# Two transformer layers on eight cores: an operand widened from 2 to 128 rows, warming products, an early normalisation, a load's place, and new instruction orders

## The chip, the cores and the metric

One Trainium2 chip (trn2), all 8 cores. Each core works on its own 2 of the 16 batches and writes its own part of the output; nothing is exchanged. The time of a run is the device time of the slowest core, in microseconds (us).

## The reference

For each batch b: x is 128 tokens by 128 features, the context is 128 by 128, tau is a number per batch, and delta is a number per context token. Two layers run one after the other, each an attention and a mixture of 8 experts:

```python
# per layer
h  = layernorm(x)
q, k, v = h @ Wq.T + bq, ctx @ Wk.T + bk, ctx @ Wv.T + bv     # 16 heads of 8
s  = (q.k per head) * tau[b] + delta[b, key];  a = softmax(s / sqrt(8))
x  = x + (a @ v) @ Wo.T + bo
h  = layernorm(x)
g  = top-2 gates of the 8 experts (h @ Wg)
x  = x + sum_e g[e] * (act(h @ W1[e] + b1[e]) @ W2[e] + b2[e])  # act: relu, then gelu
```

All 8 experts are computed for every token, and the gates of those not picked are 0.

## The kernel before

All tiles are 128 partitions high; everything is float32 but the warming products. The residual x of both batches stays in `early_sb` as X. Pieces of work have names that all engines share, and in them the last numbers are the layer, the batch and a part:

- `shift` (L323): delta, placed into the rows that the keys need, as a product of `shifts_sb` with itself. The tile has 2 rows (L169): delta and ones, and the matrix that says where they go. ScalarE copies the result to `shift_tile` (L468). `rows` (L327) spreads the biases of the output projection and of the second router over all partitions in the same way, from the same tile.
- `key0` and `key1` (L333, L340): keys of layer 0 by batch and halves, and of layer 1. VectorE's `keys` (L581) and `late_keys` (L592) add bias and shift.
- `xT1` (L354): transpose of the normalised x, copied by ScalarE's `turned` (L478). `q` (L360) in two halves, read by ScalarE (`queries`, L486) and VectorE (`queries`, L633).
- `A` (L371): 16 heads' scores, as 16 products with 32 rows. VectorE takes four maxima (L645, 128x512). `mT` (L379) transposes them, VectorE adds them to the queries (`queries_with_maxima`, L652), and `B` (L386) makes the scores again with the maxima taken off, for ScalarE's exponentials (L500).
- `PV` (L395), four parts, copied by VectorE and ScalarE (`heads`, L658 and L505); `pT` (L401), four transposes; `denominators` and `softmax_end` (L665, L670); `oT` (L405) and `turned_heads` (L677); `wo` (L409) and `add_to_stream` (L684).
- `xT2` (L354) and ScalarE's `stream` (L510), `lg` (L415) with the 13 or 16 small VectorE steps of `router`, `H` (L432) with ScalarE's `hidden_units` (L524), `Y` (L439) with VectorE's `weigh` (L759), `gT` and `gb` (L419, L424).
- `fill` (L319): warming products, 128x128 by 256 columns in bf16 on a tile of zeros, whose result nobody reads. `fill:15,7,0` is 15 of them into bank 7.

Layernorm is `statistics` (L604), `aggregate` (L608), `guard_variance` (L612) on VectorE, a power on GpSimd (L286), and `normalise` (L616) on VectorE again.

The order is written out by hand for each engine: `ORDER` for TensorE, and a list of calls for ScalarE, VectorE and GpSimd. An engine takes its pieces in this order and waits at each for the semaphores that it needs; so one late piece holds all behind it. Eight PSUM banks of 512 columns are shared: batch 1 uses banks 0 to 3, batch 0 banks 4 to 7, and a piece waits until the earlier use of its bank has been read. `H` alternates between two of them, and batch 0's second one (bank 5) holds `key1:2` and `key1:3` before. The layer-1 ScalarE order has three table loads by hand (`load_table`, L533), between gelu and exponential.

Loads: the SP queue issues x of batch 0 (64 KB, `in_first`), then x of batch 1 with tau and the biases (74.5 KB, `in_early`), then the unit matrix with layer 0's query weights (128 KB, `in_ident`), then the rest. ScalarE's queue issues the context with layer 0's key weights and then `shifts`. GpSimd starts with memsets (L293 to L300), and its powers come behind them.

## Time and profile before

| | |
|---|---|
| median of 3 runs (range) | 110.33 us (109.74 to 110.44) |
| the profiled execution's own time | 109.71 us |
| its span, slowest core | 107.9 us |
| spans of the 8 cores | 106.4 to 107.9 us |
| TensorE busy | 102.8 us (95%) |
| VectorE, ScalarE, GpSimd busy | 60.2, 61.2, 11.3 us |

The span runs from the first to the last instruction of a core; what lies around it is 109.71 - 107.9 = 1.8 us. TensorE's products are pipelined, so a busy TensorE is not one at its peak, and its warming products count as busy too.

### The profile page before, as it was taken

Reading aid. Unit: us, or ns where it says so; the run is one execution under the profiler, and the core shown is the slowest. Engines: PE = TensorE matmul, PEld = TensorE weight load, DVE = VectorE, ACT = ScalarE, POOL = GpSimd, SP = SyncE. Lnnn points to the kernel's source line nnn. Section 1 sums busy time; section 2 is a strip of 40 time slices with the busy share of each in tenths; the row PEclk is TensorE's granted clock in tenths of the full one; section 3 lists DMA queues with packets and bytes.
Section 4 is the critical chain, followed back from the end, with each engine's and each line's share of the span. In section 5 each row is a group of like instructions: output and inputs, shape, how many; then the busy total and the mean of one; then the engine's idle time right before and its main releaser. Section 6 shows DMA issues by size and latency. Waiting matters only on the chain.

```text
span 107.9 us, 2868 instructions; the slowest of 8 cores (106.4 to 107.9 us)
## 1 busy us (share of the span) xinstructions
PE 102.8 (95%) x1077; PEld 92.0 (85%) x1077; DVE 60.2 (56%) x212; ACT 61.2 (57%) x181; POOL 11.3 (10%) x21
## 2 busy tenths in 40 slices
PE   6998999999999999999999998999999999999991
PEld 4597867587799999999998896899986999999990
DVE  5755693977856472544752377784913467712321
ACT  2335047304966777277458941784499646777650
POOL 8810000002002000020000002800000024100000
PEclk9999999999999999999999999999999999999999
DMA  2789999999982000000000000000000000000000
GB/s 56 156 254 323 339 316 325 302 332 345 339 292 106 3 0 0 6 0 0 0 0 6 0 0 6 0 3 0 6 0 0 0 0 9 24 0 0 0 6 24
DMA packets 3489, 9.66 MB, mean 89 GB/s; under 512 B 394, under 2 KB 1298, under 8 KB 3476
## 3 DMA queue, kind: packets, MB, share of 16 engines
q1 hardware_dynamic: 3328, 9.27, 27.4%
q8 instruction: 9, 0.15, 0.6%
q10 hardware_dynamic: 148, 0.20, 0.5%
...
HBM read 9.34 MB, written 0.13 MB: 88 GB/s over the span
## 4 chain that ended last, share of the span: by engine, by line
PE 92%; DVE 2%; ACT 2%; issue 1%
PE bank L432 28%; PE bank L439 26%; PE bank L319 6%; PE bank L386 4%; PE bank L360 4%; PE bank L395 4%; PE bank L371 3%; PE bank L401 3%; PE bank L333 2%; PE bank L379 2%; PE bank L340 2%; ACT probs L500 1%; PE bank L354 1%; PE bank L323 1%; PE bank L409 1%
## 5 line engine op out<-in xcount | busy, mean ns | idle before, releaser
L524 ACT ACTIVATE hidden<-bank,late_sb 128x128 f32<-128x128 f32 x128 | 39.2, 366 | 21.3 <-PE bank L432 21.0
L432 PE MATMUL bank<-xt,w_sb 128*128 128x128 f32 x256 | 38.5, 279 | 0.3 <-ACT hidden L524 0.3
L439 PE MATMUL bank<-w_sb,hidden 128*128 128x128 f32 x256 | 37.2, 277 | 0.1
L432 PEld LDWEIGHTS bank<-xt,w_sb 128*128 128x128 f32 x256 | 32.9, 192 | 1.0 <-ACT hidden L524 0.5
L439 PEld LDWEIGHTS bank<-w_sb,hidden 128*128 128x128 f32 x256 | 32.7, 192 | 0.6 <-DVE early_sb L759 0.2
L759 DVE SCALAR_TENSOR_TENSOR early_sb<-bank,gates,early_sb 128x128 f32<-128x128 f32 x32 | 11.2, 349 | 19.2 <-PE bank L439 18.8
L645 DVE TENSOR_REDUCE max_cols<-bank 128x4 f32<-128x512 f32 x16 | 10.1, 685 | 4.9 <-PE bank L371 4.9
L286 POOL TENSOR_TENSOR rstd<-var_eps,minus_half 128x1 f32<-128x1 f32 x8 | 4.4, 549 | 77.9 <-DVE var_eps L612 77.8
L500 ACT ACTIVATE probs<-bank 128x512 f32<-128x512 f32 x16 | 8.4, 602 | 5.4 <-PE bank L386 5.4
L319 PE MATMUL bank<-warm 128*128 128x256 bf16 x41 | 7.5, 327 | 1.1 <-DVE warm L770 1.1
L319 PEld LDWEIGHTS bank<-warm 128*128 128x128 bf16 x41 | 4.7, 120 | 2.7 <-DVE warm L770 1.1
L395 PE MATMUL bank<-probs,v_sb 128*32 128x128 f32 x128 | 5.4, 280 | 0.1
L360 PE MATMUL bank<-xt,spread_sb 128*128 128x128 f32 x32 | 5.3, 313 | 0.0
L371 PE MATMUL bank<-k_tile,q_tile 32*128 32x128 f32 x128 | 4.7, 282 | 0.5 <-DVE q_tile L633 0.5
L486 ACT ACTIVATE q_tile<-bank,q_bias,tau_sc 128x128 f32<-128x128 f32 x8 | 3.2, 454 | 3.3 <-PE bank L360 3.3
L360 PEld LDWEIGHTS bank<-xt,spread_sb 128*128 128x128 f32 x32 | 4.8, 227 | 0.1
L371 PEld LDWEIGHTS bank<-k_tile,q_tile 32*128 32x128 f32 x128 | 4.0, 186 | 0.9 <-issue 0.7
L386 PE MATMUL bank<-q_max,k_tile 32*128 32x128 f32 x128 | 4.7, 283 | 0.0
L386 PEld LDWEIGHTS bank<-q_max,k_tile 32*128 32x128 f32 x128 | 4.0, 186 | 0.8 <-issue 0.6
L633 DVE TENSOR_SCALAR q_tile<-bank,tau_sc,q_bias 128x128 f32<-128x128 f32 x8 | 2.9, 405 | 2.8 <-PE bank L360 2.8
L658 DVE COPY heads_t<-bank 128x128 f32<-128x128 f32 x12 | 3.2, 288 | 1.8 <-PE bank L395 1.8
L395 PEld LDWEIGHTS bank<-probs,v_sb 128*32 128x32 f32 x128 | 2.9, 108 | 1.4 <-ACT probs L500 0.3
(87 smaller groups left out, 97.2 us busy)
## 6 DMA issues: line engine op xcount, KB each, us to landing
...
early_sb<-early SPq DMA_DIRECT2D x1, 74.5 KB, 3.1
...
```

Of the source, the lines that this page charges most:

```text
L286: pool.tensor_tensor(rstd[:, at], var_eps[:, at], minus_half[:, at], ALU.pow).then_inc(rstd_ready[b], 1)
L319: pe.matmul(bank[piece[2]][:, 0:T], warm[:, 0:P], warm[:, :], start=True, stop=True)
L360: last = pe.matmul(bank_of(piece)[:, columns(n)], spread_unit(layer, "q", 2 * half + n), xt[:, b, :], start=True, stop=True)
L371: last = pe.matmul(bank[first_bank(b) + u][:, columns(j)], q_tile[quadrant(u), b, j, :], k_tile[quadrant(u), layer, b, j, :], start=True, ...
L386: last = pe.matmul(bank[first_bank(b) + u][:, columns(j)], k_tile[quadrant(u), layer, b, j, :], q_max[quadrant(u), b, j, :], start=True, s ...
L395: last = pe.matmul(bank_of(piece)[quadrant(j), 0:P], v_sb[:, layer, b, HG * j + u, :], probs[:, b, u, columns(j)], start=True, stop=True)
L432: last = pe.matmul(bank_of(piece)[:, columns(n)], w_sb[:, layer, e, columns(2 * half + n)], xt2[:, b, :], start=True, stop=True)
L439: last = pe.matmul(y_of(layer, b, e), hidden_of(layer, b, e)[:, c, :], w_sb[:, layer, e, FF + c * P:FF + (c + 1) * P], start=c == 0, stop= ...
L500: act.activation(probs[:, b, u, :], bank[n][:, :], ACT.Exp).then_inc(reading(("B", layer, b, 0), n), 1)
L524: ins = act.activation(hidden_of(layer, b, e)[:, c, :], bank_of(piece)[:, columns(n)], (ACT.Relu, ACT.Gelu)[layer], bias=late_sb[:, C_B1 + ...
L645: dve.tensor_reduce(max_cols[:, b, :, at], bank[n][:, :].rearrange("p (j s) -> p j s", s=P), AX.X, ALU.max, negate=True)\
L759: dve.scalar_tensor_tensor(out=X[:, b, :], in0=y_of(layer, b, e), scalar=gates[:, b, e:e + 1], in1=X[:, b, :], op0=ALU.mult, op1=ALU.add). ...
```

## The change

- `shifts_sb` has 128 rows instead of 2. GpSimd zeroes it first of all (a 128x648 memset ahead of its others), ScalarE's queue waits for that before it issues the load of `shifts` into rows 0 and 1, and both products on it run with 128 rows.
- Warming products: 17 instead of 15 at the start, then 1, 6 and 7 where there were 4 and 3; between `xT2:0,0` and `lg:0,0` 1 instead of 7; in layer 1's last attention 3 + 1 instead of 5 + 1. In all 42 instead of 41.
- On the SP queue the unit matrix goes ahead of batch 1's x. `query_biases` now comes ahead of `statistics(0,0,1)`, which waited for `in_early` alone before, and so waits for it too.
- VectorE normalises batch 0 as soon as its power is there, and does batch 1's statistics and the query biases behind it.
- `key0:1,1` goes ahead of `A:0,0`, and VectorE makes all keys of layer 0 ahead of the first maxima. `q:0,1,0` goes ahead of `mT:0,0`.
- In layer 0's second attention `B:0,1` goes ahead of `key1:1` and `key1:2`; `PV:0,1,0` and `PV:0,1,1` go between `xT2:0,0` and `lg:0,0`; `key1:3` comes behind them, and `oT:0,1` comes two H and one Y earlier. VectorE normalises ahead of all `late_keys` and scatters these and the heads among the router's steps.
- In layer 1 `xT1:1,1` and its queries come about three pieces earlier, `Y:1,0,3,1` goes between two `PV` of batch 1, and the exponential's table is loaded one `hidden_units` earlier. In both layers Y pieces move back by one to three places against H.

```diff
-fill:15,7,0 shift:0 key0:0,0 xT1:0,0 key0:0,1 q:0,0,0 q:0,0,1 key0:1,0 xT1:0,1 A:0,0 key0:1,1 q:0,1,1 value:0 rows:0 fill:4,0,1
-mT:0,0,0 mT:0,0,1 q:0,1,0 fill:3,2,2 B:0,0,0 B:0,0,1 A:0,1 PV:0,0,0 PV:0,0,1 PV:0,0,2 pT:0,0,0 pT:0,0,1 PV:0,0,3 fill:2,5,3
-pT:0,0,2 pT:0,0,3 value:1 fill:2,2,4 mT:0,1,0 mT:0,1,1 oT:0,0 key1:0 fill:2,7,5 wo:0,0 key1:1 key1:2 key1:3 B:0,1,0 B:0,1,1
-xT2:0,0 fill:7,4,6 lg:0,0 H:0,0,0,0 PV:0,1,0 PV:0,1,1 H:0,0,0,1 PV:0,1,2 PV:0,1,3 pT:0,1,0 pT:0,1,1 H:0,0,1,0 pT:0,1,2 pT:0,1,3
-H:0,0,1,1 Y:0,0,0,0 oT:0,1 H:0,0,2,0 Y:0,0,0,1 wo:0,1 H:0,0,2,1 Y:0,0,1,0 H:0,0,3,0 Y:0,0,1,1 H:0,0,3,1 Y:0,0,2,0 xT2:0,1
+fill:17,7,0 shift:0 key0:0,0 xT1:0,0 key0:0,1 q:0,0,0 q:0,0,1 key0:1,0 key0:1,1 xT1:0,1 fill:1,1,1 A:0,0 q:0,1,1 value:0 rows:0
+fill:6,3,2 q:0,1,0 mT:0,0,0 mT:0,0,1 fill:7,3,3 B:0,0,0 B:0,0,1 A:0,1 PV:0,0,0 PV:0,0,1 PV:0,0,2 pT:0,0,0 pT:0,0,1 PV:0,0,3
+fill:2,5,4 pT:0,0,2 pT:0,0,3 value:1 fill:2,2,5 mT:0,1,0 mT:0,1,1 oT:0,0 key1:0 fill:2,7,6 wo:0,0 B:0,1,0 B:0,1,1 key1:1 key1:2
+xT2:0,0 PV:0,1,0 PV:0,1,1 fill:1,2,7 lg:0,0 pT:0,1,0 pT:0,1,1 PV:0,1,2 PV:0,1,3 key1:3 H:0,0,0,0 pT:0,1,2 pT:0,1,3 H:0,0,0,1
+oT:0,1 H:0,0,1,0 Y:0,0,0,0 wo:0,1 H:0,0,1,1 Y:0,0,0,1 H:0,0,2,0 Y:0,0,1,0 H:0,0,2,1 Y:0,0,1,1 xT2:0,1 H:0,0,3,0 lg:0,1 Y:0,0,2,0
...
-H:0,1,7,1 gb:0,1 wo:1,0 Y:0,1,5,1 Y:0,1,6,0 Y:0,1,6,1 Y:0,1,7,0 Y:0,1,7,1 xT2:1,0 lg:1,0 H:1,0,0,0 H:1,0,0,1 H:1,0,1,0 Y:1,0,0,0
-xT1:1,1 H:1,0,1,1 Y:1,0,0,1 q:1,1,0 q:1,1,1 H:1,0,2,0 H:1,0,2,1 Y:1,0,1,0 A:1,1 H:1,0,3,0 H:1,0,3,1 Y:1,0,1,1 Y:1,0,2,0
-H:1,0,4,0 Y:1,0,2,1 mT:1,1,0 mT:1,1,1 H:1,0,4,1 H:1,0,5,0 B:1,1,0 B:1,1,1 Y:1,0,3,0 Y:1,0,3,1 Y:1,0,4,0 PV:1,1,0 PV:1,1,1 gT:1,0
-pT:1,1,0 PV:1,1,2 PV:1,1,3 pT:1,1,1 pT:1,1,2 fill:5,2,7 pT:1,1,3 fill:1,3,8 H:1,0,5,1 Y:1,0,4,1 oT:1,1 H:1,0,6,0 Y:1,0,5,0
...
+gb:0,1 wo:1,0 Y:0,1,5,0 Y:0,1,5,1 Y:0,1,6,0 Y:0,1,6,1 Y:0,1,7,0 Y:0,1,7,1 xT2:1,0 lg:1,0 H:1,0,0,0 H:1,0,0,1 xT1:1,1 H:1,0,1,0
+q:1,1,0 q:1,1,1 H:1,0,1,1 H:1,0,2,0 Y:1,0,0,0 A:1,1 H:1,0,2,1 H:1,0,3,0 Y:1,0,0,1 Y:1,0,1,0 H:1,0,3,1 Y:1,0,1,1 mT:1,1,0
+mT:1,1,1 H:1,0,4,0 H:1,0,4,1 B:1,1,0 B:1,1,1 Y:1,0,2,0 Y:1,0,2,1 Y:1,0,3,0 PV:1,1,0 PV:1,1,1 Y:1,0,3,1 PV:1,1,2 PV:1,1,3
+pT:1,1,0 pT:1,1,1 pT:1,1,2 gT:1,0 fill:3,2,8 pT:1,1,3 fill:1,3,9 H:1,0,5,0 Y:1,0,4,0 oT:1,1 H:1,0,5,1 Y:1,0,4,1 wo:1,1 H:1,0,6,0
...
-        shifts_sb, shift_tile = sb("shifts_sb", [2, N_SHIFTS]), sb("shift_tile", [P, T])
+        shifts_sb, shift_tile = sb("shifts_sb", [P, N_SHIFTS]), sb("shift_tile", [P, T])
...
             sp.dma_start(early_sb[:, 0:P], early[:, 0:P]).then_inc(in_first, 16)
+            sp.dma_start(ident_sb[:, :], ident_q).then_inc(in_ident, 16)
             sp.dma_start(early_sb[:, P:N_EARLY], early[:, P:N_EARLY]).then_inc(in_early, 16)
-            sp.dma_start(ident_sb[:, :], ident_q).then_inc(in_ident, 16)
...
+            pool.memset(shifts_sb[:, :], 0.0).then_inc(shift_zeros, 1)
             pool.memset(b2_sb[:, :, :], 0.0).then_inc(gate_zeros, 1)
...
-            act.dma_start(shifts_sb[:, :], shifts).then_inc(in_shifts, 16)
+            act.wait_ge(shift_zeros, 1)
+            act.dma_start(shifts_sb[0:2, :], shifts).then_inc(in_shifts, 16)
...
             def query_biases():
+                dve.wait_ge(in_early, 16)
...
-            statistics(0, 0, 0); aggregate(0, 0, 0); guard_variance(0, 0, 0); statistics(0, 0, 1); aggregate(0, 0, 1)
-            guard_variance(0, 0, 1); query_biases(); normalise(0, 0, 0); normalise(0, 0, 1); keys(0, 0); keys(0, 1); keys(0, 2)
-            keys(0, 3); queries(0, 0); keys(1, 0); keys(1, 1); maximum(0, 0, 0); maximum(0, 0, 1); maximum(0, 0, 2)
-            maximum(0, 0, 3); queries(0, 1); keys(1, 2); queries_with_maxima(0, 0, 0); queries_with_maxima(0, 0, 1); keys(1, 3)
+            statistics(0, 0, 0); aggregate(0, 0, 0); guard_variance(0, 0, 0); normalise(0, 0, 0); query_biases()
+            statistics(0, 0, 1); aggregate(0, 0, 1); keys(0, 0); guard_variance(0, 0, 1); keys(0, 1); keys(0, 2); keys(0, 3)
+            normalise(0, 0, 1); queries(0, 0); keys(1, 0); keys(1, 2); keys(1, 1); keys(1, 3); maximum(0, 0, 0); maximum(0, 0, 1)
+            maximum(0, 0, 2); maximum(0, 0, 3); queries(0, 1); add_attention_bias(0, 0); queries_with_maxima(0, 0, 0)
...
-            guard_variance(0, 1, 0); late_keys(0); late_keys(1); normalise(0, 1, 0); late_keys(2); late_keys(3); router(0, 0, 0)
-            router(1, 0, 0); router(2, 0, 0); router(3, 0, 0); heads(0, 1, 0); router(4, 0, 0); heads(0, 1, 1); router(5, 0, 0)
-            router(6, 0, 0); router(7, 0, 0); router(8, 0, 0); heads(0, 1, 2); router(9, 0, 0); router(10, 0, 0); router(11, 0, 0)
-            router(12, 0, 0); denominators(0, 1); softmax_end(0, 1); turned_heads(0, 1); weigh(0, 0, 0); add_to_stream("wo", 0, 1)
+            statistics(0, 1, 0); aggregate(0, 1, 0); guard_variance(0, 1, 0); normalise(0, 1, 0); late_keys(0); late_keys(1)
+            heads(0, 1, 0); heads(0, 1, 1); router(0, 0, 0); router(1, 0, 0); router(2, 0, 0); router(3, 0, 0); router(4, 0, 0)
+            heads(0, 1, 2); router(5, 0, 0); late_keys(2); router(6, 0, 0); late_keys(3); router(7, 0, 0); denominators(0, 1)
+            router(8, 0, 0); softmax_end(0, 1); router(9, 0, 0); router(10, 0, 0); router(11, 0, 0); turned_heads(0, 1)
```

## Rows read from the trace of the kernel before

**Rows 1.** The page: engines' busy time; the chain that ended last, by engine

```profile
PE 102.8 (95%) x1077; PEld 92.0 (85%) x1077; DVE 60.2 (56%) x212; ACT 61.2 (57%) x181; POOL 11.3 (10%) x21
...
PE 92%; DVE 2%; ACT 2%; issue 1%
```

**Rows 2.** Chain of waits, core 0: start us, us, what; the first 16 us

```profile
4.44 1.15 PE bank L323 x2
...
7.81 1.71 PE bank L360 x8
9.54 0.74 DVE q_tile L633 x2
...
10.53 1.17 PE bank L371 x32
...
13.23 0.64 PE bank L327 x2
```

**Rows 3.** The same chain, 22 to 84 us

```profile
22.39 0.43 PE bank L340 x2
...
26.05 0.76 PE bank L319 x7
...
48.52 0.89 PE bank L360 x8
...
66.62 0.41 issue
...
83.29 0.55 PE bank L319 x5
```

**Rows 4.** TensorE's first scores (L371), in order of time, cores 3 and 5

```profile
10.83 1.17 PE L371 MATMUL bank<-k_tile,q_tile 32*128 32x128 f32 x32 [0.42 <-DVE q_tile L633]
...
9.22 1.17 PE L371 MATMUL bank<-k_tile,q_tile 32*128 32x128 f32 x32 [0.46 <-DVE q_tile L633]
```

**Rows 5.** All cores: spans of core 3 and core 5

```profile
core 3: 107.9 us, clock 1.000
...
core 5: 106.4 us, clock 1.000
```

**Rows 6.** Core 7, stretch, length, busy us of PE, PEld, DVE, ACT, POOL, clock, DMA

```profile
6.00:8.00 2.00, 1.39 (x8) 1.28 (x9) 1.14 (x6) 0.75 (x3) 0.00 (x0) 0.78 0.98 167
8.00:10.00 2.00, 2.00 (x11) 2.00 (x11) 0.90 (x4) 1.20 (x4) 0.00 (x0) 0.50 0.86 232
10.00:12.00 2.00, 2.00 (x39) 1.55 (x38) 1.07 (x4) 0.28 (x1) 0.00 (x0) 0.86 1.01 313
```

**Rows 7.** In order of time, core 0, first 10 us: GpSimd, then VectorE

```profile
0.73 0.31 POOL L293 MEMSET b_sb<- 128x256 f32 x1 [0.29 <-POOLq L864]
...
1.30 1.80 POOL L297 MEMSET v_sb<- 128x2048 f32 x1
...
4.24 0.55 POOL L286 TENSOR_TENSOR rstd<-var_eps,minus_half 128x1 f32<-128x1 f32 x1
4.35 0.29 DVE L604 BATCH_NORM_STATS2 stats<-early_sb 128x6 f32<-128x128 f32 x1 [0.19 <-DMA early_sb<-early]
...
5.44 0.62 DVE L616 TENSOR_SCALAR xn<-early_sb,mv,rstd 128x128 f32<-128x128 f32 x2
```

**Rows 8.** ScalarE, first use of ident_sb, core 6; VectorE's four keys, core 5

```profile
6.52 0.31 ACT L462 ACTIVATE spread_sb<-ident_sb 128x128 f32<-128x128 f32 x1 [2.59 <-DMA ident_sb<-ident_q]
...
6.49 1.28 DVE L581 SCALAR_TENSOR_TENSOR k_tile<-bank,early_sb,shift_tile 128x128 f32<-128x128 f32 x4
```

**Rows 9.** Three stretches of core 0, columns as in rows 6

```profile
23.38:31.34 7.96, 7.96 (x106) 6.51 (x105) 6.16 (x27) 4.76 (x15) 0.55 (x1) 1.00 1.02 344
...
25.15:30.78 5.63, 5.63 (x87) 4.65 (x80) 4.25 (x22) 4.24 (x13) 0.00 (x0) 1.00 1.01 346
29.63:30.48 0.85, 0.85 (x10) 0.85 (x9) 0.70 (x5) 0.34 (x2) 0.00 (x0) 1.00 0.98 328
```

**Rows 10.** In order of time, core 0: VectorE's first late_keys

```profile
24.36 0.87 DVE L592 SCALAR_TENSOR_TENSOR k_tile<-bank,early_sb,shift_tile 128x256 f32<-128x256 f32 x2
```

More of the change, by code:

```diff
@@ L560, in _ @@
+            hidden_units(1, 1, 5, 0); hidden_units(1, 1, 5, 1); hidden_units(1, 1, 6, 0); hidden_units(1, 1, 6, 1)
+            hidden_units(1, 1, 7, 0); hidden_units(1, 1, 7, 1)
         @block.vector
@@ L799, in _ @@
-            maximum(1, 1, 3); weigh(1, 0, 1); weigh(1, 0, 2); queries_with_maxima(1, 1, 0); queries_with_maxima(1, 1, 1)
-            weigh(1, 0, 3); heads(1, 1, 0); heads(1, 1, 1); turned_gates(1, 0); heads(1, 1, 2); denominators(1, 1)
-            softmax_end(1, 1); turned_heads(1, 1); weigh(1, 0, 4); add_to_stream("wo", 1, 1); statistics(1, 1, 1)
-            aggregate(1, 1, 1); add_to_stream("gb", 1, 0); guard_variance(1, 1, 1); weigh(1, 0, 5); normalise(1, 1, 1)
-            weigh(1, 0, 6); router(0, 1, 1); router(1, 1, 1); router(2, 1, 1); router(3, 1, 1); router(4, 1, 1); router(5, 1, 1)
@@ new lines, in _ @@
+            weigh(0, 0, 4); add_to_stream("gb", 0, 0); weigh(0, 0, 5); weigh(0, 0, 6); weigh(0, 0, 7); statistics(1, 0, 0)
+            aggregate(1, 0, 0); guard_variance(1, 0, 0); normalise(1, 0, 0); add_attention_bias(1, 0); weigh(0, 1, 0); queries(1, 0)
+            maximum(1, 0, 0); maximum(1, 0, 1); maximum(1, 0, 2); maximum(1, 0, 3); weigh(0, 1, 1); weigh(0, 1, 2)
+            queries_with_maxima(1, 0, 0); queries_with_maxima(1, 0, 1); heads(1, 0, 0); heads(1, 0, 1); weigh(0, 1, 3)
+            heads(1, 0, 2); turned_gates(0, 1); denominators(1, 0); softmax_end(1, 0); weigh(0, 1, 4); turned_heads(1, 0)
@@ new lines, in _ @@
+            router(9, 1, 0); router(10, 1, 0); router(11, 1, 0); queries(1, 1); router(12, 1, 0); router(13, 1, 0); router(14, 1, 0)
+            router(15, 1, 0); maximum(1, 1, 0); maximum(1, 1, 1); maximum(1, 1, 2); maximum(1, 1, 3); weigh(1, 0, 0); weigh(1, 0, 1)
+            queries_with_maxima(1, 1, 0); queries_with_maxima(1, 1, 1); weigh(1, 0, 2); heads(1, 1, 0); heads(1, 1, 1)
+            weigh(1, 0, 3); heads(1, 1, 2); turned_gates(1, 0); denominators(1, 1); softmax_end(1, 1); turned_heads(1, 1)
@@ L810, in constants @@
+            weigh(1, 1, 4); add_to_stream("gb", 1, 1); weigh(1, 1, 5); weigh(1, 1, 6); weigh(1, 1, 7)
 def constants():
```

97 lines of the change are left out of this document (45 added, 52 removed).

## The prediction

> **What bounds the kernel now.** I read the page first: TensorE is busy for 95% of the span, and the chain that ended last runs on TensorE for 92% [rows 1]. So only three kinds of time on TensorE can go: work at the lower clock, warming products and short holes. The chain of waits, in order of time, shows where they lie. The reader is to see there that a piece of eight products of 128 columns (L360) takes 1.71 us in the first 10 us [rows 2] and 0.89 us at 48 us [rows 3]: 214 ns against 111 ns each, so TensorE starts at 1.2 GHz and works at 2.4 GHz later. The clock column reads 1.00 for core 0 all the same, so for the start I go by durations; only core 7 has 0.50 in it, from 8 to 10 us [rows 6].
>
> Then I compared the cores. Core 3 starts its first scores at 10.83 us, core 5 at 9.22 us [rows 4]; both are preceded by a hole of over 0.4 us, in which TensorE waits for VectorE's queries. Their spans are 107.9 and 106.4 us [rows 5]. From the first scores to the end it is therefore 107.9 - 10.83 = 97.1 us on core 3, 97.2 us on core 5, and 107.9 - 10.53 = 97.4 us on core 0 [rows 2]. The rest of the kernel is alike on all cores, and the slowest core is set by when its first scores start. That is the place where the change works; behind it, holes and warming products are all that new orders can win.
>
> **1. The start: first scores.** TensorE's side. The 15 warming products end at 4.44 us on core 0; two more at 225 ns (3.38 us over 15, from the same chain, [rows 2] for where it ends) put `shift` at 4.9 us. The product of 2 rows took 1.15 us at the lower clock [rows 2] and 0.64 us at the higher one (L327), where a pair of 256 columns with 128 rows takes 0.43 us [rows 2, 3]. So I take the 128-row pair at 0.86 us. Then `key0`, a transpose, `key0` again and eight `q` follow without a hole; at 1.2 GHz throughout they would end at 9.3 us, as 4.9 + 0.86 + 0.85 + 0.21 + 0.85 + 1.71. The question is when the clock rises. On core 5 the scores start 1.6 us before those of core 3 [rows 4], about the half of what TensorE does at the lower clock on core 0 between `shift` and the scores; the early cores rose at the end of the warming products, the late ones had to pass the 2-row product and all behind it first. I take it that a product on 2 rows does too little for the clock, and that with 128 rows the late cores rise some 2 to 3 us earlier. Then `q` ends at about 8.2 us instead of 9.3 us.
>
> VectorE's side ends later, and I think it is the new bound. The change puts the unit matrix (128 KB) ahead of batch 1's x (74.5 KB). On core 6 ScalarE could use the unit matrix at 6.52 us only [rows 8]; the two loads together have the same bytes in both kernels, so batch 1's x with the biases now lands there, at up to 6.5 us, where VectorE had it at 4.35 us on core 0 [rows 7]. Behind it stand batch 1's statistics and the biases (4.35 to 5.44 us, 1.09 us [rows 7]), four keys (up to 1.28 us [rows 8]), one normalisation (0.31 us, half of the pair's 0.62 [rows 7]) and the queries (0.74 us [rows 2]), then the 0.24 us to the first scores that stand in the chain between 9.54 + 0.74 and 10.53 us. That is 3.66 us as durations; successive VectorE instructions overlap by some 0.05 to 0.08 us each in these rows, so 3.3 to 3.7 us. 6.5 + 3.4 = 9.9 us for the worst core; on a core like 0, where the load would land at 6.0 us, 9.4 us. The normalisation of batch 0 "at once" wins nothing: it waits for GpSimd's power, and GpSimd now begins with a 128x648 memset. A memset costs 0.31 us for 256 columns and 1.80 us for 2048 [rows 7], 0.83 ns a column, so 0.6 us more. The power, which ran at 4.24 us without a wait for GpSimd, starts at 4.7 to 4.8 us and ends at 5.3 us; the normalisation comes at 5.35 us against 5.44 us before. The load of `shifts` starts some 0.3 us later, behind ScalarE's wait, and is covered by the warming products; if that cover is gone, `shift` is late by as much. Nothing else stands behind that wait: ScalarE's first copy waits for the context anyway.
>
> First scores on the slowest core: 9.9 us against 10.53 to 10.83 us. With 97.3 us behind it, 107.2 us for 107.9: **-0.7 us**. Bounds: 0 (the clock rises as late as before) and -1.4 us (the load lands at 6.0 us on all cores).
>
> **2. The wait for the maxima of batch 0.** `key0:1,1` (0.45 us) goes into the hole ahead of the scores, and `rows` gets shorter by 0.2 us; but what ends last here are four maxima, and the work moved out is replaced by warming products and `q:0,1,0`. Nothing is won from either. Then one bias addition (0.2 us) instead of one set of keys stands ahead of the queries with maxima; seven warming products, 0.76 us [rows 3], replace `q:0,1,0` and three, 0.88 us. **-0.1 us**, bounds -0.3 and +0.2.
>
> **3. Layer 0's second attention.** Before, the stretch from the end of `wo:0,0` to `oT:0,1` is 23.38 to 31.34 us, 7.96 us [rows 9], in which TensorE reads busy throughout, since warming products and short waits between pieces count, with 7.05 us of real work and 0.91 us of warming products (0.76 us [rows 3]) and small holes. Now `oT:0,1` comes two H and one Y earlier, 1.34 us of work less ahead of it, and `PV:0,1,0` and `PV:0,1,1` cover what six warming products (0.65 us) covered. That would be a win if VectorE kept up. It does not, by my count: it normalises first and waits about 0.7 us for the power, in which it made two `late_keys` (0.87 us [rows 10]) before. From that normalisation on it has to do all that it did from 25.15 to 30.78 us, 4.25 us [rows 9], less four router steps that now come later (0.70 us [rows 9]), plus the two `late_keys` (0.8 us): 4.35 us, without a hole. It starts 1.77 us after `wo:0,0`, as before, so `softmax_end` starts at 1.77 + 4.35 = 6.1 us at the earliest and ends at 6.45 us; with the router's chained steps, each of which waits for the one before, I take 6.7 us for `oT:0,1`. TensorE has 5.4 us of real work for these 6.7 us; a hole of some 1 us opens, half of it at `H:0,0,0,1`, which waits until `late_keys(3)` has read bank 5. Wasted: 6.7 - 5.4 = 1.3 to 1.4 us against 0.9 us. **+0.5 us**, bounds -0.4 (VectorE hides it all) and +1.0.
>
> **4. Layer 1.** In the second attention `Y:1,0,3,1` (0.45 us) stands between `PV` pieces in the time when TensorE waits for ScalarE's four exponentials and the table load behind them; before, five warming products stood there (0.55 us [rows 3]). What ends last is ScalarE's copy of the last heads, and it doesn't move: the table is loaded one `hidden_units` earlier, but the scores `B` follow that piece as closely as before. So 0.45 us of work is done in a wait. Behind `wo:1,0` there are six Y halves instead of five, which takes 0.2 us of a hole; and `xT1:1,1` now comes 1.3 us earlier, but its normalisation waits for a power that waits for the last `weigh`, which opens 0.2 us. The hole of 0.41 us ahead of `lg:1,0` [rows 3] stays, as the same copy is waited for. **-0.45 us**, bounds -0.8 and +0.2.
>
> **Sum.** -0.7 - 0.1 + 0.5 - 0.45 = -0.75 us. Against the profiled execution's own 109.71 us (span 107.9 us and 1.8 us around it) that is 109.0 us. That execution is 0.6 us below the median of the runs, 110.33 us, as the late cores' first scores differ from run to run; from the median I get 109.6 us, and since the runs with the latest cores win most, I take 109.5 us.
>
> **Rivals.** *A, more is won.* Batch 1's x lands at 6.0 us or earlier everywhere, the slowest first scores are at 9.4 us, and VectorE hides the stretch of part 3: 110.33 - 1.3 - 0.1 + 0 - 0.45 = 108.5 us. For it: on most cores the unit matrix landed nearer 6.0 than 6.5 us. Against it: the slowest of eight counts, and VectorE's 4.35 us are a plain sum. Chance 0.30.
>
> *B, the clock does not come earlier*, so the change doesn't do what it is built for: the 2 rows were not what kept it low. Then `q` ends at 9.5 to 9.7 us and the first scores are at 10.65 us: -0.15 - 0.1 + 0.5 - 0.45 = -0.2, 110.1 us. For it: core 7's clock fell again at 7 us in spite of an early rise [rows 6], so the start is at the edge in more ways than by the 2-row product. Chance 0.13. The Trainium skill (TensorE: Matmul & The Clock Gate, Part 2, the step on LDWEIGHTS) says that the row count of the operand doesn't matter for the time of its load; by it the 128-row pair would take what the 2-row pair takes, and B would end at 110.4 us. The trace doesn't agree (0.64 us with 2 rows, 0.43 us with 128). The same page (Part 1) says that the point where the clock rises varies from run to run with where the first products fall; the cores of this one execution agree, 9.22 against 10.83 us, and by that rule a late core can be left in any set of eight.
>
> *C, the clock falls in a new hole: slower.* Core 7 shows what a hole at the start does: TensorE was busy for only 1.39 us between 6 and 8 us, and its clock reads 0.78, 0.50 and 0.86 in three stretches of 2 us [rows 6], which is 0.5 for 0.9 + 2.0 + 0.6 = 3.4 us; at half the rate they cost 1.7 us. The change makes two such holes at the higher clock, up to 1 us ahead of the first scores on cores that rise early, and 1 us at `H:0,0,0,1` and `oT:0,1`. One fall in full costs 1.7 us: 109.6 + 1.7 = 111.3 us; both, 113.0 us. It decides as soon as a fall costs more than the 0.75 us won. Against it: core 5 had holes too and didn't fall, and work stands closely around the second hole. Chance 0.12.
>
> **How the numbers follow.** Forecast 0.45, A 0.30, B 0.13, C 0.12. The predicted time is the forecast's, 109.5 us; its own range is 108.9 to 110.0 us. The range over all is 108.2 to 111.0 us: A with its bound, B, and a fall that costs part of its price; one in full lies outside. About 1% is what a measurement of this kernel can tell from no change, 1.1 us: faster than 109.2 us are A and a part of the forecast, 0.40; slower than 111.4 us is most of C, 0.11; between them 0.49.
>
> **What would show it.** In the profile after: `q` at 111 ns each on all cores from 7 us on; first scores at 9.4 to 9.9 us on every core, released by VectorE, with `query_biases` waiting for a load until 5.7 to 6.5 us; GpSimd's first power at 4.7 us; a hole of 0.5 to 1 us in front of `oT:0,1` with VectorE busy without a hole before it; no hole and four warming products fewer before `pT:1,1,3`. I am wrong in part 1 if a core starts its first scores after 10.3 us, in part 3 if `oT:0,1` follows `wo:0,0` by less than 6.2 us, and in C's favour if a clock of 0.50 stands in a row after 10 us.

## The result

The changed kernel takes 109.57 us, median of 13 runs (109.23 to 111.77), beside 110.34 us (109.74 to 111.47) for the kernel before in the same runs: 0.9937 times the time, interval 0.9914 to 0.9959. Measured again on another chip it is 0.9962 (0.9928 to 0.9997). So it is faster by 0.4 to 0.6%, less than the 1% that the prediction took as the least that can be told from no change, though both intervals lie below 1. The forecast was 109.5 us. Ratios and their intervals leave out executions over 1.5% above the fastest of the same kernel; medians count all.

The inside agrees less well than the total. The page of the changed kernel:

```profile
PE 101.2 (93%) x1078; PEld 91.0 (84%) x1078; DVE 59.9 (55%) x212; ACT 61.6 (57%) x181; POOL 11.9 (11%) x22
...
PE 84%; DVE 4%; DMA 4%; issue 3%; ACT 1%; SPq 1%
```

TensorE's part of the chain fell from 92% [rows 1] to 84%; a DMA is new in it with 4%, and "issue" grew from 1% to 3%. The spans of its cores (before: [rows 5]):

```profile
core 0: 107.6 us, clock 1.000
core 1: 108.3 us, clock 1.000
...
core 4: 108.3 us, clock 1.000
...
core 7: 106.7 us, clock 1.000
```

This one execution took 110.08 us, more than the profiled one of before (109.71 us), though the median is lower. The chain of waits of core 1 names the members (start us, us, what; compare [rows 2, 3]):

```profile
1.64 4.13 DMA early_sb<-early
...
8.12 0.89 PE bank L334 x8
...
9.23 1.10 PE bank L372 x32
...
18.71 1.89 issue
...
28.99 0.40 DVE k_tile L594
```

The DMA is the load of batch 1's x, which part 1 of the prediction named. Behind it eight products take 0.89 us, 111 ns each: the higher clock, 2.4 GHz, where before it was 214 ns [rows 2]. Before, the wait at this place was 0.3 us at most, and no step of the prediction has it. In order of time, TensorE on core 1 (start us, us, line, operation, in brackets the idle time ahead and its releaser):

```profile
18.43 0.28 PE L320 MATMUL bank<-warm 128*128 128x256 bf16 x1
20.61 0.27 PE L320 MATMUL bank<-warm 128*128 128x256 bf16 x1 [1.89 <-issue]
```

These are the two warming products of `fill:2,5,4`. The second waits for nothing: same operands, same bank. The cores, by the start of their first scores (`A:0,0`), this wait, and the rest of the span:

| core | 0 | 1 | 2 | 3 | 4 | 5 | 6 | 7 |
|---|---|---|---|---|---|---|---|---|
| before: first scores | 10.53 | 10.53 | 10.30 | 10.83 | 10.54 | 9.22 | 9.61 | 10.39 |
| before: wait | 0.3 | - | - | - | 0.3 | - | 0.3 | - |
| after: first scores | 10.17 | 9.16 | 9.22 | 9.32 | 9.91 | 9.14 | 9.64 | 8.93 |
| after: wait | - | 1.9 | 0.2 | 0.5 | 1.1 | 0.5 | 0.6 | 0.5 |

Core 0: 10.17 + 97.4 = 107.6 us; core 1: 9.16 + 97.3 + 1.9 = 108.3 us; core 4: 9.91 + 97.3 + 1.1 = 108.3 us. Before it was 97.1 us behind the first scores, on three cores with 0.3 us of wait. So the start came out earlier, and two things took most of it back: the wait, and 0.1 to 0.35 us more behind it.

**What the wait is.** I counted products up to it: the windows that end there have 208 products and 209 weight loads (x208, x209; a load goes ahead of its product), before at `mT:0,1,0` and after at the warming product. So in both kernels it is the 209th product that waits.

```profile
0.00:21.62 21.62, 19.76 (x208) 14.94 (x209) 14.86 (x43) 8.24 (x20) 4.72 (x13) 1.00 0.87 259
```

```profile
0.00:20.59 20.59, 17.23 (x208) 13.38 (x209) 14.25 (x41) 8.08 (x19) 5.28 (x14) 1.00 0.84 252
```

The first is core 0 of before, the second core 1 of after (columns as in [rows 6], with counts). Another operation, another bank, the same place in TensorE's stream of instructions; and 2.2 to 2.6 us ahead of its end a packet of 16 KB on the instruction queue starts on every core, in the stretch in which the experts' weights arrive. In the DMA view of core 1 from 18 to 19 us (queue, kind: packets, MB, share of the engines):

```profile
q8 instruction: 1, 0.02, 5.6%
```

I read it as TensorE waiting for the next part of its own program. Eight more such packets follow on this core, and the only other wait of "issue" ahead of a product is 0.21 us long. Only experiments can say whether the weights are what holds this one up.

### The profile page after: what moved, and what is told of

Read it like the earlier page. It is cut to its first block, busy times and chain, and to the rows that moved or that the text cites. A ratio compares the mean times of both kernels' runs of the same rounds, so it can differ in the third digit from the quotient of the medians.

```text
span 108.3 us, 2871 instructions; the slowest of 8 cores (106.7 to 108.3 us)
## 1 busy us (share of the span) xinstructions
PE 101.2 (93%) x1078; PEld 91.0 (84%) x1078; DVE 59.9 (55%) x212; ACT 61.6 (57%) x181; POOL 11.9 (11%) x22
## 4 chain that ended last, share of the span: by engine, by line
PE 84%; DVE 4%; DMA 4%; issue 3%; ACT 1%; SPq 1%
PE bank L440 27%; PE bank L433 26%; PE bank L387 4%; PE bank L396 4%; DMA early_sb<-early 4%; PE bank L361 4%; PE bank L372 3%; PE bank L320 3%; PE bank L402 2%; PE bank L341 2%; PE bank L380 2%; ACT probs L502 1%; PE bank L355 1%; PE bank L410 1%; PE bank L425 1%
## 5 line engine op out<-in xcount | busy, mean ns | idle before, releaser
L320 PE MATMUL bank<-warm 128*128 128x256 bf16 x42 | 8.2, 332 | 3.0 <-issue 1.9
L618 DVE TENSOR_SCALAR xn<-early_sb,mv,rstd 128x128 f32<-128x128 f32 x8 | 2.7, 344 | 3.7 <-POOL rstd L286 3.7
L361 PEld LDWEIGHTS bank<-xt,spread_sb 128*128 128x128 f32 x32 | 4.0, 191 | 0.9 <-DVE k_tile L583 0.5
L402 PEld LDWEIGHTS bank<-ident_sb,heads_t 128*128 128x128 f32 x16 | 1.9, 140 | 3.3 <-issue 2.5
L686 DVE TENSOR_TENSOR early_sb<-bank,early_sb 128x128 f32<-128x128 f32 x8 | 2.3, 290 | 3.8 <-PE bank L425 2.7
```

The lines of the kernel that those rows point to most:

```text
L320: pe.matmul(bank[piece[2]][:, 0:T], warm[:, 0:P], warm[:, :], start=True, stop=True)
L361: last = pe.matmul(bank_of(piece)[:, columns(n)], spread_unit(layer, "q", 2 * half + n), xt[:, b, :], start=True, stop=True)
```

## The experiments

Ratios are to the kernel before in the same call (median 109.78 us for the first four, 110.26 us for the next four, 110.18 us for the last four). "Behind" is the span less the start of the first scores.

**1. The loads in the old order.** The changed kernel with batch 1's x again ahead of the unit matrix:

```diff
             sp.dma_start(early_sb[:, 0:P], early[:, 0:P]).then_inc(in_first, 16)
+            sp.dma_start(early_sb[:, P:N_EARLY], early[:, P:N_EARLY]).then_inc(in_early, 16)
             sp.dma_start(ident_sb[:, :], ident_q).then_inc(in_ident, 16)
-            sp.dma_start(early_sb[:, P:N_EARLY], early[:, P:N_EARLY]).then_inc(in_early, 16)
```

> The changed kernel with one thing undone: batch 1's x with tau and the biases is sent ahead of the unit matrix again. Theory L (the load of batch 1's x sets the first scores in the changed kernel): it lands at 4.0 to 4.9 us instead of 5.8 to 6.8 us, VectorE's queue behind it runs earlier, and what ends last is the unit matrix at 5.7 to 6.5 us; first scores at 8.5 to 9.4 us on all cores instead of 8.93 to 10.17 us, and the time 0.5 to 1.0 us below the changed kernel's. Rival (VectorE's own queue is too long wherever the load lands): first scores within 0.2 us of the changed kernel's, time the same.

Measured: 109.13 us, 0.9925 (0.9895 to 0.9955). First scores at 8.92 to 9.35 us on seven cores, against 8.93 to 10.17 us in the changed kernel; on core 3 at 10.19 us, since there the unit matrix came late:

```profile
7.01 0.31 ACT L464 ACTIVATE spread_sb<-ident_sb 128x128 f32<-128x128 f32 x1 [2.78 <-DMA ident_sb<-ident_q]
```

So either order has a core that waits for whichever load is second, until about 7 us. The 0.5 to 1.0 us that I expected in time didn't come. By the ratios the orders can't be told apart; by the cores the new one wins nothing. For comparison, VectorE and then TensorE of core 0 of the changed kernel:

```profile
5.30 0.35 DVE L618 TENSOR_SCALAR xn<-early_sb,mv,rstd 128x128 f32<-128x128 f32 x1 [0.98 <-POOL rstd L286]
6.80 0.17 DVE L767 TENSOR_SCALAR tau_sc<-early_sb 128x2 f32<-128x2 f32 x1 [1.16 <-DMA early_sb<-early]
```

```profile
6.40 0.71 PE L361 MATMUL bank<-xt,spread_sb 128*128 128x128 f32 x4
8.42 0.71 PE L361 MATMUL bank<-xt,spread_sb 128*128 128x128 f32 x4 [1.31 <-DVE k_tile L583]
...
10.17 1.17 PE L372 MATMUL bank<-k_tile,q_tile 32*128 32x128 f32 x32
```

The normalisation is at 5.30 us, and then VectorE stands for 1.16 us in front of `query_biases`, with all keys queued behind it; `q:0,0,1` needs the bank that `keys(0, 1)` empties, and with it TensorE stands too, for 1.31 us.

**2. Two rows again.** The changed kernel with the old operand, all else new:

```diff
-        shifts_sb, shift_tile = sb("shifts_sb", [P, N_SHIFTS]), sb("shift_tile", [P, T])
+        shifts_sb, shift_tile = sb("shifts_sb", [2, N_SHIFTS]), sb("shift_tile", [P, T])
```

(without the memset and ScalarE's wait)

> The changed kernel with the shifts' tile of 2 rows again, without its memset on GpSimd and without ScalarE's wait; 17 warming products and all new orders stay. Theory C (the 2-row product kept the clock at the lower level on some cores): products of 128 columns before the first scores take 214 ns on some cores until 9 us or later, and these cores start their first scores at 10.2 us or later; the slowest core is 0.3 to 0.8 us later than in the changed kernel. Rival (the two more warming products do it): every core at 111 ns from 7 us on, and the time as the changed kernel's or 0.1 us less, since GpSimd's first power comes 0.5 us earlier.

Measured: 110.80 us, where the kernel before has 109.78 us, and by the ratio 1.0018 (0.9972 to 1.0065). On cores 2 and 7 the low clock stays until 9.6 to 10 us, and their first scores are at 10.92 and 11.19 us; the other six are at 8.84 to 9.73 us. TensorE on core 2:

```profile
4.79 1.22 PE L323 MATMUL bank<-shifts_sb 2*128 2x256 f32 x2
...
8.02 1.86 PE L360 MATMUL bank<-xt,spread_sb 128*128 128x128 f32 x8
...
10.92 1.17 PE L371 MATMUL bank<-k_tile,q_tile 32*128 32x128 f32 x32
```

Eight `q` in 1.86 us: the low clock. In the changed kernel `shift` takes 0.60 to 0.72 us on six cores and 1.06 us on two, and `q` has 111 ns a product on every core. For the slowest core, what the change won at the start hangs on the rows. But six of eight cores rise early here with 2 rows, where in the profiled execution of the kernel before only cores 5 and 6 do; the two more warming products may have a part in that. They weren't tried alone.

**3. Fewer instructions, same warming.** If the wait belongs to a count, fewer and wider warming products should put it further on in the work. The changed kernel with products of 512 columns for the fills 0, 2 and 3:

```diff
+                    first = piece[3] in (0, 2, 3)
+                    for _ in range(piece[1] // 2 if first else 0):
+                        pe.matmul(bank[piece[2]][:, :], warm[:, 0:P], warm[:, :], start=True, stop=True)
+                    for _ in range(piece[1] % 2 if first else piece[1]):
```

> The changed kernel with the warming products of three pieces (17, 6 and 7 of 256 columns) issued with 512 columns: 9, 3 and 4 products, the same columns in all, 14 products fewer in the program. Theory F (TensorE's wait without a releaser stands at the 209th product because the next block of its program has not arrived, and it comes at a time of its own): the wait moves to 14 products later in the work, is reached 1 to 1.5 us later, and shrinks from 0.2 to 1.9 us to under 0.5 us on every core; the time is 0.3 to 0.7 us below the changed kernel's. Rival (the wait belongs to what is at that place in the work, a warming product between two transposes): it stays there with its length, and the time is the same.

Measured: 110.33 us, 1.0021 (0.9991 to 1.0051), no gain. The wait moved on in the work, from the second warming product of `fill:2,5,4` to the third or fourth product of `mT:0,1`, now the 206th or 207th. What stays the same is the number of all recorded instructions of TensorE ahead of it, with weight loads and waits for semaphores: 446 in the kernel before, 443 in the changed one, 443 or 444 here. The wait is 0.2 us on four cores and 0.4 us on two, but 0.7 and 1.8 us on the others, so it shrank on most cores and not on the slowest. The instruction packet came later too (18.0 to 19.7 us for 16.6 to 18.4 us), which fits a request that follows TensorE's progress. On core 3 the wait was 1.80 us, and the clock fell behind it (columns of the windows as in [rows 6]; the last but two is the clock):

```profile
22.79 0.33 PE L383 MATMUL bank<-ident_sb,max_cols 128*128 128x128 f32 x1 [1.80 <-issue]
```

```profile
24.00:26.00 2.00, 2.00 (x34) 1.82 (x33) 0.98 (x5) 0.00 (x0) 0.55 (x1) 0.54 1.02 363
26.00:28.00 2.00, 2.00 (x13) 1.32 (x5) 0.86 (x3) 1.57 (x3) 0.00 (x0) 0.61 1.07 336
```

Its span is 110.6 us; beside 9.78 us, the 97.45 us of a core without a wait, and 1.8 us, the fall leaves 1.6 us. That is rival C's mechanism, seen on one core of one execution, in a place the prediction didn't name; core 1 of the changed kernel waited 1.89 us and kept its clock.

**4. The weights held back.** The changed kernel, with the fourth expert and all behind it sent only when `PV:0,0,3` is done:

```diff
+                    if (layer, e) == (0, 3):
+                        sp.wait_ge(*full(("PV", 0, 0, 3)))
```

> The changed kernel, but the SP queue waits with the fourth and later experts' weights until layer 0's first attention has its last PV part (some 18 us). Theory Q (the program's block is fetched over the same DMA engines as the experts' weights and waits behind them): with the queues empty from about 12 us on, the wait at the 209th product is under 0.2 us on every core, and the time is 0.3 to 0.7 us below the changed kernel's, unless a late expert stops an H, which would show as a wait for a load of w_sb. Rival (the fetch has a latency of its own): the waits stay at 0.2 to 1.9 us.

Measured: 109.03 us, 0.9901 (0.9861 to 0.9942). No core has the wait any more, and the spans are 106.4 to 106.9 us. Core 0, the instruction packet from 13 to 14 us, and the stretch around it (the last columns are clock, DMA share and GB/s):

```profile
q8 instruction: 1, 0.02, 7.3%
```

```profile
12.00:14.00 2.00, 2.00 (x18) 1.58 (x16) 2.00 (x7) 0.87 (x3) 0.00 (x0) 1.00 0.08 25
```

The same packet, with the DMA engines nearly idle, costs nothing. It also starts 4.2 to 4.7 us behind the first scores on every core, where it started 7.0 to 9.2 us behind them in the changed kernel. That the weights' transfers hold it up is shown. What that is worth in time is less sure: the interval overlaps that of the changed kernel's first comparison (0.9914 to 0.9959), and the two weren't run side by side. The Trainium skill has a rule that would make it so (DMA: Bandwidth & Descriptors, on queues, rings and completion order): each DMA engine takes turns between its queues and finishes a whole packet of one before it goes to the next. This run agrees with it; it doesn't show the turns themselves.

**5. The changed kernel again**, unaltered, on the second chip.

> The changed kernel itself, unaltered, beside the others of this series, since the chip of the first four experiments gave a lower time for the kernel before (109.78 us) than the first comparison. Both theories: ratio to the kernel before 0.991 to 0.998 and waits of 0.2 to 1.9 us at the 209th product on most cores.

Measured: 109.88 us, 0.9962 (0.9928 to 0.9997). The wait is there again on seven of eight cores, 0.3 to 1.3 us. On core 6 the clock fell behind it, as in number 3, here in the changed kernel itself:

```profile
20.43 0.37 PE L320 MATMUL bank<-warm 128*128 128x256 bf16 x1 [1.34 <-issue]
```

```profile
20.00:22.00 2.00, 1.57 (x8) 1.50 (x8) 0.61 (x3) 0.00 (x0) 0.00 (x0) 0.59 1.05 320
22.00:24.00 2.00, 2.00 (x10) 1.75 (x9) 0.81 (x3) 0.38 (x1) 0.00 (x0) 0.56 0.96 326
24.00:26.00 2.00, 2.00 (x39) 1.72 (x38) 1.22 (x5) 0.22 (x1) 0.25 (x1) 1.00 0.97 328
```

0.41 and 0.44 of two stretches of 2 us are 1.7 us at most; in the core's span of 109.6 us, 9.53 + 97.4 + 1.3 + 1.4, the fall leaves 1.4 us.

The slowest core of this execution is another one, core 7, at 109.8 us, and it sets the 111.63 us. It is late from the start, in the changed kernel, with 128 rows and 17 warming products:

```profile
5.62 1.22 PE L324 MATMUL bank<-shifts_sb 128*128 128x256 f32 x2 [0.75 <-DMA shifts_sb<-shifts]
...
8.55 1.92 PE L361 MATMUL bank<-xt,spread_sb 128*128 128x128 f32 x8
...
11.51 1.17 PE L372 MATMUL bank<-k_tile,q_tile 32*128 32x128 f32 x32
```

The load of `shifts` came 0.75 us behind the warming products, and the clock stayed low until the first scores, later than on any core of the kernel before. It isn't the wait alone: core 5 waited 0.68 us at the same place, and its `q` has 111 ns a product.

**6. The hold in the kernel before.** The edit of experiment 4, in the kernel before.

> The kernel before with only the hold on the fourth and later experts' weights. Theory Q: the kernel before pays the fetch too, but little (0.3 us on three cores in its profile, at the same 209th product), since its products before that place were slower; so it gains at most 0.3 us, and the changed kernel with the hold beats it by 0.7 to 1.2 us, more than the 0.7 us between the two kernels without it. Rival (the hold wins by something else, less load on the memory while attention runs): it gains 0.7 us or more here as well.

Measured: 109.60 us, 0.9951 (0.9917 to 0.9984). That is 0.5 us, more than the 0.3 us that I expected at most. The wait is gone there too; behind the first scores it is 97.1 to 97.3 us on seven cores. The late starts stay, at 10.0 to 10.5 us on six. The slowest core of an execution has a span over 108.2 us in 14 of 23 executions of the kernel before on this chip, and in none of 12 with the hold. So the kernel before seems to pay more for the fetch in many executions than in its profiled one; no trace shows such an execution.

**7. Hold and old load order together**, in the changed kernel.

> The changed kernel with the hold and with batch 1's x sent ahead of the unit matrix. Theory: the two gains are in different places, but the slowest core with the hold alone starts its first scores at 9.36 us, and with the old load order the cores stood at 8.92 to 9.35 us but for one at 10.19 us, whose unit matrix landed at 7.0 us. So 0 to 0.3 us below the hold alone; if the unit matrix is late on one core, as much as 0.8 us above it.

Measured: 109.04 us, 0.9891 (0.9843 to 0.9939), what the hold alone gives. First scores at 8.92 to 9.53 us.

**8. The 128 rows alone.** The kernel before with one part of the change:

```diff
-        shifts_sb, shift_tile = sb("shifts_sb", [2, N_SHIFTS]), sb("shift_tile", [P, T])
+        shifts_sb, shift_tile = sb("shifts_sb", [P, N_SHIFTS]), sb("shift_tile", [P, T])
...
+            pool.memset(shifts_sb[:, :], 0.0).then_inc(shift_zeros, 1)
...
-            act.dma_start(shifts_sb[:, :], shifts).then_inc(in_shifts, 16)
+            act.wait_ge(shift_zeros, 1)
+            act.dma_start(shifts_sb[0:2, :], shifts).then_inc(in_shifts, 16)
```

> The kernel before with the tile of 128 rows alone: the memset on GpSimd, ScalarE's wait, and products with 128 rows; 15 warming products and all old orders. Theory C: all cores rise by 7.1 us, and what ends last is the unit matrix at 5.7 to 6.5 us and the queries behind it; first scores at 9.2 to 9.7 us on all cores and a time 0.6 to 1.2 us below the kernel before: the whole gain of the change is in this part. Rival (15 warming products aren't enough): some cores still at 214 ns until 9 us, first scores over 10.2 us, and the time the same.

Measured: 108.97 us, 0.9883 (0.9827 to 0.9939). The interval overlaps that of the whole change on this chip by a little (0.9928 to 0.9939), so the two are likely, not certainly, apart; that this part does no less than the whole is clear. Seven cores start their first scores at 9.04 to 9.67 us. Core 0, and below it core 3, the late one:

```profile
4.62 0.70 PE L324 MATMUL bank<-shifts_sb 128*128 128x256 f32 x2 [0.38 <-DMA shifts_sb<-shifts]
...
6.95 1.16 PE L361 MATMUL bank<-xt,spread_sb 128*128 128x128 f32 x8
...
9.13 1.17 PE L372 MATMUL bank<-k_tile,q_tile 32*128 32x128 f32 x32 [0.47 <-DVE q_tile L635]
```

```profile
5.05 1.22 PE L324 MATMUL bank<-shifts_sb 128*128 128x256 f32 x2 [0.61 <-DMA shifts_sb<-shifts]
...
8.14 1.73 PE L361 MATMUL bank<-xt,spread_sb 128*128 128x128 f32 x8
...
10.90 1.17 PE L372 MATMUL bank<-k_tile,q_tile 32*128 32x128 f32 x32 [0.47 <-DVE q_tile L635]
```

With 15 warming products `shift` waits for its load, which now goes out behind the memset. Where that hole was 0.61 us, the clock stayed low until 9.7 us (1.22 us for the pair, 1.73 us for eight `q`). So the rows don't make the early rise certain, as core 7 of number 5 shows for the whole change.

**9 and 12. Rows and two more warming products**, in the kernel before, with the hold (9) and without (12):

```diff
-fill:15,7,0 shift:0 key0:0,0
+fill:17,7,0 shift:0 key0:0,0
```

> The kernel before with the tile of 128 rows, 17 warming products at the start instead of 15, and the hold on the experts' weights; all old orders. Theory: the two more products cover the later load of shifts, whose wait of 0.3 to 0.6 us in the 128-row kernel left one core at the lower clock until 9.7 us; so no core's first scores are after 9.8 us, behind them 97.1 us as in the kernel before without its fetch wait; slowest span 106.9 us, time 108.5 to 108.8 us. Rival (the new orders are needed for the gain): no better than the changed kernel with the hold, 109.03 us.

> The kernel before with the tile of 128 rows and 17 warming products, without the hold. Theory: first scores as in the kernel with the hold, under 9.8 us on all cores; but the 209th product comes two pieces earlier and 1 us earlier in time, so waits of 0.2 to 0.7 us for the program stand there on some cores; time 0.2 to 0.5 us above the kernel with the hold, about 109.0 us.

Measured: 109.01 us, 0.9903 (0.9875 to 0.9931), and 109.33 us, 0.9895 (0.9847 to 0.9943). First scores at 8.83 to 9.94 us and 8.84 to 10.02 us, no core at 10.5 us or later. Without the hold one core of eight waits, 0.3 us. Number 9 misses its expectation: it is no better than number 8, where three cores wait 0.3 to 0.6 us. Behind the first scores it has 97.2 to 97.4 us without any wait for the program, where number 8 has 97.1 us on most cores; I don't know why. In the kernel of before the hold gave 0.5%, and on top of the rows nothing that shows.

**10. New start, old rest, hold.** The changed kernel's pieces up to `wo:0,0`, and behind them the orders of before on all engines.

```diff
-fill:2,5,4 pT:0,0,2 pT:0,0,3 value:1 fill:2,2,5 mT:0,1,0 mT:0,1,1 oT:0,0 key1:0 fill:2,7,6 wo:0,0 B:0,1,0 B:0,1,1 key1:1 key1:2
...
+PV:0,0,3 fill:2,5,4 pT:0,0,2 pT:0,0,3 value:1 fill:2,2,5 mT:0,1,0 mT:0,1,1 oT:0,0 key1:0 fill:2,7,6 wo:0,0 key1:1 key1:2
+key1:3 B:0,1,0 B:0,1,1 xT2:0,0 fill:7,4,7 lg:0,0 H:0,0,0,0 PV:0,1,0 PV:0,1,1 H:0,0,0,1 PV:0,1,2 PV:0,1,3 pT:0,1,0 pT:0,1,1
...
```

> The changed kernel with the hold, its orders up to the first output projection (wo of layer 0, batch 0) kept, and all behind it in the old order on TensorE, ScalarE and VectorE. Theory W (behind wo the new orders waste 0.6 us in layer 0's second attention and 0.3 us at the last router, and win 0.4 us in layer 1's attentions, 0.5 to 0.6 us in all on the wrong side): from the first scores to the end 96.9 us instead of 97.5 us, and the slowest span 0.5 us below the changed kernel's with the hold. Rival (the work is saturated and order moves nothing): 97.4 to 97.6 us.

Measured: 108.76 us, the lowest median of all, 0.9891 (0.9862 to 0.9919). Behind the first scores it is 96.9 to 97.0 us on six cores, where number 4, which differs in nothing but those orders, has 97.4 to 97.6 us. So the new orders behind `wo:0,0` cost 0.4 to 0.6 us. Cores 3 and 7 have 97.6 and 97.9 us: there `Y:0,0,0,0`, the 329th product, waits 0.57 and 0.84 us. Core 3, TensorE and the hidden units of its expert on ScalarE:

```profile
29.51 0.68 PE L443 MATMUL bank<-w_sb,hidden 128*128 128x128 f32 x4 [0.57 <-ACT hidden L529]
```

```profile
26.08 0.66 ACT L529 ACTIVATE hidden<-bank,late_sb 128x128 f32<-128x128 f32 x2
26.92 0.62 ACT L529 ACTIVATE hidden<-bank,late_sb 128x128 f32<-128x128 f32 x2 [0.18 <-PE bank L436]
```

The profile lays the wait on ScalarE, but these hidden units were done by 27.6 us. 701 instructions of TensorE are ahead of it, some 256 more than the 443 to 446 ahead of the other wait, and a packet of the instruction queue starts 3.0 us before its end on both cores. So it looks like the next fetch, now among the weights that the hold had put off; no run tests that.

**11. The last router piece one Y later**, in the changed kernel with the hold:

```diff
-xT2:1,1 H:1,0,7,1 lg:1,1 Y:1,0,6,0
+xT2:1,1 H:1,0,7,1 Y:1,0,6,0 lg:1,1
```

> The changed kernel with the hold and one piece moved: Y:1,0,6,0 ahead of lg:1,1. Theory: TensorE's wait of 0.2 us at lg:1,1 comes from ScalarE, whose copy of the turned x stands behind the hidden units of H:1,0,7,0; with 0.45 us of work in between it goes, and from the first scores to the end it takes 97.2 us instead of 97.5 us. Rival (the copy's wait is made up later): 97.5 us.

Measured: 108.88 us, 0.9874 (0.9845 to 0.9902); behind the first scores 97.0 to 97.2 us, some 0.35 us less than number 4. In number 4, core 7, first ScalarE, then TensorE:

```profile
86.25 0.63 ACT L528 ACTIVATE hidden<-bank,late_sb 128x128 f32<-128x128 f32 x2 [0.71 <-PE bank L435]
86.77 0.28 ACT L514 ACTIVATE xt<-bank 128x128 f32<-128x128 f32 x1
```

```profile
86.32 0.61 PE L435 MATMUL bank<-xt,w_sb 128*128 128x128 f32 x4
87.14 0.36 PE L418 MATMUL bank<-late_sb,xt 128*128 128x8 f32 x2 [0.21 <-issue]
```

`lg:1,1` needs ScalarE's copy of the stream, which stands behind the two `hidden_units` of `H:1,0,7,0`. From H to lg it is 0.82 us, where such a piece takes 0.45 us: 0.37 us lost, though the brackets show only 0.21 us and lay it on "issue". With a Y between them the same copy is hidden (number 11, core 2):

```profile
86.30 0.61 PE L435 MATMUL bank<-xt,w_sb 128*128 128x128 f32 x4
86.74 0.61 PE L442 MATMUL bank<-w_sb,hidden 128*128 128x128 f32 x4
87.19 0.29 PE L418 MATMUL bank<-late_sb,xt 128*128 128x8 f32 x2
```

Numbers 4, 8, 10 and 11, measured on three chips, lie within 0.3 us of each other, and their intervals overlap: there is no best of them to name. The simplest is the kernel before with 128 rows.

## Why the prediction came out right, and where it didn't

To price parts 2 to 4, I took the start of each piece less that of `A:0,0`, for core 7 of before and core 7 of number 4 (the changed orders without the wait). Half a Y or H is 0.447 us.

| piece | `wo:0,0` | `oT:0,1` | `A:1,0` | `A:1,1` | `oT:1,1` | `lg:1,1` | `gT:1,1` |
|---|---|---|---|---|---|---|---|
| before | 12.21 | 20.49 | 39.95 | 62.25 | 74.23 | 78.71 | 89.28 |
| number 4 | 12.01 | 19.25 | 39.95 | 61.30 | 73.34 | 78.15 | 89.61 |

**Part 1, the start: the mechanism was right in the first profile, forecast -0.7 us.** The higher clock was there by the first `q`, at 6.4 to 7.1 us, on all cores, in place of the 10 us of the late ones. Numbers 2 and 8 show that the rows do most of it: without them two cores stay low, and alone they bring seven of eight early. The new bound was the load of batch 1's x behind the unit matrix: `query_biases` ran at 5.80 us on core 1 and 6.80 us on core 0, the forecast said 5.7 to 6.5 us. First scores came at 10.17 us at the latest, forecast 9.9 us, and at 8.93 us at the earliest, forecast 9.4 us. The power ran at 4.71 us, as predicted (4.7 us). From before's latest first scores, 10.83 us, it is 0.7 us earlier; not foreseen was that `q:0,0,1` waits for `keys(0, 1)`.

The low clock is rarer for it, and not gone. A core with a mean clock of 0.98, which is one fall like core 7's [rows 6], stands in 23 of 67 executions of the kernel before (3 of 31 on one chip, 20 of 36 on the two others), and in none of 46 of the versions with 128 rows and no wait above 0.6 us for the program at that place (numbers 4 and 7 to 12; executions below 120 us alone are counted). A core that is low from the start reads 1.00 and isn't in this count. Such cores are left: core 3 of number 8, and in the changed kernel core 7 of number 5, whose first scores at 11.51 us are past the 10.3 us by which part 1 called itself wrong. The step had set the late load of `shifts` at nothing, as covered by the warming products; 17 of them didn't cover it there, by 0.75 us.

The prediction says that the trace doesn't agree with the Trainium skill on row counts, and that is a misreading. The Trainium skill (TensorE: Matmul & The Clock Gate, Part 2, the step on LDWEIGHTS) says that the row count doesn't matter for the time of a weight load. The pair of `rows` took 0.64 us on 2 rows [rows 2] and takes 0.45 us on 128 rows, but its weight loads take the same time (before, core 0, and after, core 1; ns, least, median and most):

```profile
L327 PEld LDWEIGHTS bank<-shifts_sb x2: 181/182/184, 13.2 to 13.3; 2*128 2x128 f32 x2
```

```profile
L328 PEld LDWEIGHTS bank<-shifts_sb x2: 192/192/192, 11.2 to 11.3; 128*128 128x128 f32 x2
```

With that the trace agrees with the rule. What differs is the overlap: on 2 rows the first product and its load start together, at 13.16 us, and on 128 rows the load starts 0.11 us ahead of the product. Why that is so, no run shows.

**Missed: the wait at the 209th product.** It isn't in any of the four parts or rivals, and takes back all of part 1's gain in the profiled execution, 1.9 and 1.1 us on two cores. Before it was 0.3 us on three cores and stood in the trace, at 21.6 us; I passed over it as one of the small holes. TensorE now gets there at 18.5 to 19.7 us instead of 20.0 to 21.7 us, with more warming products on the way and an earlier start, and the packet, sent earlier as well, falls deeper into the time of the weights' loads. That both are at work, and not only one, wasn't tried.

**Part 2, forecast -0.1 us:** -0.2 us, by `wo:0,0`.

**Part 3, forecast +0.5 us:** +0.65 us. `oT:0,1` started 6.8 us after the end of `wo:0,0` on core 1, forecast 6.7 us, with VectorE the last to finish and half the hole at `H:0,0,0,1`:

```profile
28.91 0.47 DVE L594 SCALAR_TENSOR_TENSOR k_tile<-bank,early_sb,shift_tile 128x256 f32<-128x256 f32 x1
...
29.65 0.29 DVE L672 TENSOR_TENSOR attn<-bank,rec 128x128 f32<-128x128 f32 x1
```

```profile
29.43 0.71 PE L433 MATMUL bank<-xt,w_sb 128*128 128x128 f32 x4 [0.43 <-DVE k_tile L594]
30.09 0.30 PE L406 MATMUL bank<-ident_sb,attn 128*128 128x128 f32 x1
```

These answer to [rows 9, 10]. By `A:1,0` the time gained in part 2 is gone (39.95 us in both), and one half of Y is still to be done: 0.2 + 0.45 = 0.65 us.

**Part 4, forecast -0.45 us:** right as far as it went, incomplete. Less the Y and H halves that were moved, -0.06 us by `A:1,1` and -0.39 us by `oT:1,1`. There is no hole ahead of `pT:1,1,3`, as forecast, but the prediction's "four warming products fewer" there is a slip: the change takes out two. Then the wait at `lg:1,1`, +0.37 us, which the step left out: it priced the pieces that moved forward, not those that moved back from between `H:1,0,7,1` and `lg:1,1`. Number 11 shows it.

**The sum.** Forecast -0.7 - 0.1 + 0.5 - 0.45 = -0.75 us. The runs show -0.7 (start) - 0.2 + 0.65 - 0.45 + 0.37 = -0.3 us without the wait, which is core 0's 107.6 us for 107.9 us; with it the profiled execution is at +0.4 us. That execution is the third highest of the 13; the median one is 0.77 us below before's, and its slowest cores are at 107.8 us, which leaves room for a wait of half a microsecond, not for 1.9 us. The other half of the 0.77 us lies with the kernel before: its median is 0.6 us above its profiled execution, which I put down to late starts, and number 6 points to the wait at the same place as well. So the total is close to the forecast although +0.37 us and a wait of up to 1.9 us are missing from it, and the second comparison has 0.4 us: its agreement is partly luck.

**The rivals.** A was not reached: its first scores at 9.4 us everywhere came in number 4 (8.92 to 9.36 us), but its hidden stretch of part 3 didn't, and the best ratio of any version, 0.9874, is 108.9 us and not 108.5 us. B is refuted as an account of most cores by numbers 2 and 8; its picture, low until the scores, came on core 7 of number 5. C's fall didn't come in the holes that it named: those were 1.31 us ahead of the scores and 0.43 us at `H:0,0,0,1`, and the clock stayed. But it came behind the wait that it didn't name, for 1.4 and 1.6 us where it gave 1.7 us: numbers 5 and 3 show it, and 4 of the changed kernel's 25 executions have a core with a mean clock of 0.98. The median doesn't contain it, so C lost, by its place and not by its mechanism.
